# Graph network with relation-masked attention: middle graphs written out, one flag load per graph ahead of attention, two banks for the P times V sums

### What does this kernel compute?

```python
# layer 0: two graph attentions, then layernorm, feed-forward (512, relu), layernorm
Wh = h @ W
e = leaky_relu(Wh @ a[:F] + swapaxes(Wh @ a[F:], 1, 2), 0.2)
h = softmax(where(adj > 0, e, NEG), axis=1) @ Wh          # twice, with W1/a1 and W2/a2
# layer 1: 8 heads of 16, four relations
attn = softmax(q @ k.T / sqrt(16), axis=-1)
for r in range(4):
    out = out + einsum('bhij,bhjd->bhid', attn * (adj == r), src @ Wv[r] + bv[r])
x = ln(src + out @ Wo + bo); return ln(x + gelu(x @ W1 + b1) @ W2 + b2)
```

### What was edited?

The five passes of the loop are written out on all five engines. ScalarE and VectorE load the flag once per graph, before the first step of attention; TensorE loads it once, at score tick 58. The branches after the halves stay, and use the register. TensorE waits for the copy to U only inside the general path. The four sums of a graph alternate between pv and a third bank, ms[2], so that a sum waits for the copy of the sum two before it.

```diff
+        def out_bank(gi):
+            return (pv, ms[2])[gi % 2]
...
-            with sp.Fori(0, B - 3) as c:
-                main((c, 1), True, True, True)
+            for c in range(B - 3):
+                main((0, c + 1), True, True, True)
...
-                nc.scalar.copy(U[:, gi, :], pv[:, :]).then_inc(sems["u_ready"], 1)
+                nc.scalar.copy(U[:, gi, :], out_bank(gi)[:, :]).then_inc(sems["u_ready"], 1)
...
+                act.wait_ge(*at("flag_ready", b, 1))
+                act.sem_inc(flag_seen, 1)
+                flag = act.value_load(FLAG[0:1, 0:1], min_val=0, max_val=1)
                 side = gat_of((gat, pre, val, post), b, has_gat)
                 for n in range(ATT):
...
                         output_out(b, n + 1, has_post)
-                        act.wait_ge(*at("flag_ready", b, 1))
-                        act.sem_inc(flag_seen, 1)
-                        flag = act.value_load(FLAG[0:1, 0:1], min_val=0, max_val=1)
                         with act.If(flag == 1):
...
                 dve.wait_ge(*at("m1_ready", b, NT))
+                dve.wait_ge(*at("flag_ready", b, 1))
+                dve.sem_inc(flag_seen, 1)
+                flag = dve.value_load(FLAG[0:1, 0:1], min_val=0, max_val=1)
...
                         dve.wait_ge(*at("u_ready", b, 2 * g + 2))
-                        dve.wait_ge(*at("flag_ready", b, 1))
-                        dve.sem_inc(flag_seen, 1)
-                        flag = dve.value_load(FLAG[0:1, 0:1], min_val=0, max_val=1)
                         with dve.If(flag == 1):
...
-                    ins = nc.tensor.matmul(pv[32 * x:32 * x + 32, :], v_of(t, w, 4 * g + x), exps[:, x, :],
+                    ins = nc.tensor.matmul(out_bank(n // NT)[32 * x:32 * x + 32, :], v_of(t, w, 4 * g + x), exps[:, x, :],
...
-                elif t == 0:
-                    pe.wait_ge(*at("u_ready", b, gi))
+                elif t == 0 and gi >= 2:
+                    pe.wait_ge(*at("u_ready", b, gi - 1))
...
+                    if tick == FLAG_TICK + 4:
+                        pe.wait_ge(*at("flag_ready", b, 1))
+                        pe.sem_inc(flag_seen, 1)
+                        flag = pe.value_load(FLAG[0:1, 0:1], min_val=0, max_val=1)
                     next(side, None)
...
                         gather(b, n)
                         g = n // (2 * NT)
-                        pe.wait_ge(*at("u_ready", b, 2 * g + 2))
-                        pe.wait_ge(*at("flag_ready", b, 1))
-                        pe.sem_inc(flag_seen, 1)
-                        flag = pe.value_load(FLAG[0:1, 0:1], min_val=0, max_val=1)
                         with pe.If(flag == 1):
+                            pe.wait_ge(*at("u_ready", b, 2 * g + 2))
                             with pe.Fori(0, NT) as tt:
```

More of the change, by code:

```diff
@@ L535, in _ @@
             main((0, 0), False, True, True)
-            with pool.Fori(0, B - 3) as c:
-                main((c, 1), True, True, True)
+            for c in range(B - 3):
+                main((0, c + 1), True, True, True)
             main((0, B - 2), True, True, False)
@@ L770, in _ @@
             main((0, 0), False, True, True)
-            with act.Fori(0, B - 3) as c:
-                main((c, 1), True, True, True)
+            for c in range(B - 3):
+                main((0, c + 1), True, True, True)
             main((0, B - 2), True, True, False)
@@ L1053, in _ @@
             main((0, 0), False, True, True)
-            with dve.Fori(0, B - 3) as c:
-                main((c, 1), True, True, True)
+            for c in range(B - 3):
+                main((0, c + 1), True, True, True)
             main((0, B - 2), True, True, False)
@@ L1387, in _ @@
             main((0, 0), False, True, True)
-            with pe.Fori(0, B - 3) as c:
-                main((c, 1), True, True, True)
+            for c in range(B - 3):
+                main((0, c + 1), True, True, True)
             main((0, B - 2), True, True, False)
```

### Where does the old version spend its time?

The page is one execution under the profiler, slowest core; times in us unless marked ns, Lnnn a source line. Parts: engine busy times, 40 slices in busy tenths (PEclk is TensorE's granted clock), DMA queues, the critical chain, the costliest instruction groups (busy, mean ns, idle before and its releaser), DMA issues.

```text
span 2312.2 us, 28449 instructions
## 1 busy us (share of the span) xinstructions
PE 1978.8 (86%) x9176; PEld 779.3 (34%) x9176; DVE 1752.0 (76%) x2088; ACT 1110.2 (48%) x1521; POOL 413.7 (18%) x159
## 2 busy tenths in 40 slices
PE   3676888898988988988898888989898998988997
PEld 1333322253224432244232542225322442243233
DVE  6575987888876778867878788777887778778761
ACT  2343446543653445635455345544465454633552
POOL 0002700064001610035100550006400130012000
PEclk8788879997998979989799888999899997988887
DMA  3115302141022300232020420213102210231000
GB/s 117 37 46 98 112 1 37 31 107 47 1 37 66 100 21 1 37 92 84 10 37 5 107 74 1 37 43 96 46 2 37 47 46 10 37 55 46 1 1 9
DMA packets 37756, 105.29 MB, mean 46 GB/s; under 512 B 5904, under 2 KB 6288, under 8 KB 37456
## 3 DMA queue, kind: packets, MB, share of 16 engines
q1 hardware_dynamic: 37584, 103.12, 18.4%
HBM read 73.35 MB, written 4.19 MB: 34 GB/s over the span
## 4 chain that ended last, share of the span: by engine, by line
issue 54%; PE 19%; POOL 11%; DVE 7%; DMA 6%; ACT 2%; POOLq 0%; DVEq 0%; SPq 0%; ACTq 0%
POOL NM L522 7%; PE pv L1301 6%; DMA AN<-in_adjT 6%; PE st L1293 4%; POOL M L515 3%; DVE MX L1005 3%; PE ms L1229 2%; PE st L1264 1%; DVE PM L1030 1%; DVE LP L879 1%; DVE LP L888 1%; PE ms L1165 1%; POOL PT L489 1%; PE ms L1209 1%; PE ms L1116 1%
## 5 line engine op out<-in xcount | busy, mean ns | idle before, releaser
L1030 DVE TENSOR_TENSOR PM<-PT,M 128x1024 f32<-128x1024 f32 x512 | 602.9, 1221 | 209.3 <-ACT PT L746 208.1
L1005 DVE TENSOR_REDUCE MX<-st 128x1 f32<-128x1024 f32 x512 | 609.0, 1219 | 159.8 <-PE st L1264 157.9
L746 ACT ACTIVATE PT<-st 128x1024 f32<-128x1024 f32 x512 | 496.2, 1020 | 292.1 <-PE st L1293 292.1
L1264 PE MATMUL st<-KS,QS 96*128 96x512 bf16 x1024 | 359.7, 455 | 127.7 <-DVE MX L1005 51.6
L489 POOL TENSOR_TENSOR PT<-PT,POW 128x8 f32<-128x8 f32 x32 | 59.0, 1844 | 1683.4 <-DVE PT L803 1683.4
L1293 PE MATMUL st<-QS,KS 99*128 99x512 bf16 x1024 | 298.2, 415 | 27.8 <-issue 20.0
L1301 PE MATMUL pv<-PM,VV 128*32 128x512 f32 x2048 | 276.0, 612 | 45.7 <-DVE PM L1030 45.7
L1229 PE MATMUL ms<-LP,WHS 128*128 128x512 f32 x512 | 251.9, 618 | 60.4 <-DVE WHS L898 59.1
L1301 PE MATMUL pv<-PT,VV 128*32 128x512 f32 x2048 | 278.5, 616 | 0.0
L654 ACT ACTIVATE LP<-LP,LMIN 128x1024 f32<-128x1024 f32 x128 | 147.0, 1149 | 181.9 <-DVE LMIN L888 181.9
L1264 PEld LDWEIGHTS st<-KS,QS 96*128 96x128 bf16 x1024 | 93.2, 108 | 374.0 <-DVE MX L1005 190.3
(11 more groups left out here) (146 smaller groups left out, 1806.9 us busy)
## 6 DMA issues: line engine op xcount, KB each, us to landing
AN<-in_adjT SPq DMA_DIRECT2D x64, 512.0 KB, 3.5
AM<-in_adjT SPq DMA_DIRECT2D x64, 512.0 KB, 3.4
QS<-QP SPq DMA_DIRECT2D x96, 128.0 KB, 5.3
KS<-QP SPq DMA_DIRECT2D x96, 128.0 KB, 5.5
XT<-in_xT SPq DMA_DIRECT2D x8, 512.0 KB, 3.6
out_T<-PM SPq DMA_DIRECT2D x8, 512.0 KB, 2.6
MAT<-in_mats SPq DMA_DIRECT2D x1, 1280.0 KB, 5.5
QS<-CR SPq DMA_DIRECT2D x48, 8.0 KB
```

What stands on the lines that cost most here:

```text
L746: nc.scalar.activation(PT[:, n % 3, 2 * pr:2 * pr + 2, :], st[pr][:, :, :], ACT.Exp).then_inc(sems["p_ready"], 1)
L1005: nc.vector.reduce_max(MX[:, g, t, h:h + 1], st[tick % 2][:, :, :].rearrange("p a n -> p (a n)"), AX.X).then_inc(sems["mx_read"], 1)
L1030: nc.vector.tensor_tensor(PM[:, n % 2, 2 * pr:2 * pr + 2, :], PT[:, n % 3, 2 * pr:2 * pr + 2, :], M1[:, t:t + 1, hs(it)].to_broadcast([P, ...
L1264: ins = nc.tensor.matmul(st[tick % 2][:, half, :], QS[0:KROWS, h, t * P:(t + 1) * P], KS[0:KROWS, h, hs(half)], start=True, stop=True)
```

### How long did it take before?

| | before |
|---|---|
| median of 3 runs | 2308.93 us (2307.37 to 2314.61) |
| profiled execution, span | 2312.2 us |
| TensorE matmul busy | 1978.8 us (86%) |
| VectorE busy | 1752.0 us (76%) |
| ScalarE busy | 1110.2 us (48%) |
| instructions executed | 28449 |
| instruction queues moved | 1.51 MB and 0.66 MB |
| 32 copies of pv to U | 562 to 586 ns each |

### What was predicted before the run?

The prediction took hand-overs between halves and graphs, where TensorE stands still, to bound the kernel. Saving 25 us at the jumps and 22 on the flag, less 4 for the moved load, gave 43 us: 2266 us, range 2246 to 2286.

### Did it help?

The edit saved 3.1% of the run time.

| | before | after |
|---|---|---|
| median | 2309.32 us (2307.37 to 2314.61) | 2238.58 us (2236.53 to 2248.11) |
| ratio, 95% interval | | 0.9693 [0.9668, 0.9718] |
| profiled execution, span | 2312.2 us | 2238.6 us |
| TensorE matmul busy | 1978.8 us | 1938.3 us |
| mean granted TensorE clock | 0.887 | 0.908 |

The change took off 70.7 us, 3.1%, more than the range 2246 to 2286 us allowed. TensorE is busy 40 us less for the same 9176 matmuls. Its clock has two levels, 1.2 and 2.4 GHz; the profile gives the mean as a share of the upper one.

The account below looks back on a forecast made before the run.

Parts of the forecast that it names:

- The flag in the middle of a graph: Between a graph's two halves of attention: copy wait, flag load, branch and issue; 1.3 us saved at each of eight middles.
- a risk that takes back: On TensorE after the change: being busier, it could be granted a lower clock, giving part back; no size given.
- The jump: At the loop's four back edges between graphs: writing the loop out saves 21 us, taken as 25 with other engines' late return.
- The forecast's floor of 5.2 us a jump: At each back edge: TensorE's wait before the next graph's scores falls to about 2.7 us; four times 5.2, 21 us.
- The flag at the ends: Between one graph's attention and the next: flag load and wait for the copy gone, 1.7 us saved at seven ends.
- The banks: At the P times V sums: alternating banks gives almost nothing, as TensorE waited for copies only 3.2 us in all.
- TensorE's load among the ticks: In the score ticks: the flag load moved there costs TensorE perhaps 0.5 us a graph, 4 us.
- The way it might have been slower: In the written-out loop: five graphs stall twice for late instructions, 52 us against 43 saved, about 2318 us; slower 0.03.

### Why the kernel got faster, and why by more than forecast

The main cause is TensorE's own wait for the copy and its flag load after each half of a graph's attention: with these two put back alone into the changed kernel, it took 2277.4 us instead of 2238.6, 38.8 of the 70.7 us. The second cause is the loop: written out alone, it took the kernel before from 2310.2 to 2280.6 us, 29.6 us. The direction and both hand-overs were forecast; that the clock behind them counts as much was not.

**The flag in the middle of a graph: forecast 1.3 us each, measured 3.1 to 4.0, 28.4 us in all.** This is the step that failed. It priced the hand-over from one half's last products to the next half's first exponential, and put what follows at nothing. The hand-over itself fell by 1.7 to 2.2 us a graph (in graph 1 from 3.08 to 1.37), 15.1 us in all eight against 10.4 forecast. The other 13.3 us came behind it: after TensorE's 2.4 to 2.7 us of idle time its clock fell, and from the first exponential to the next copy it took 1.4 to 2.0 us longer than after the change. With useless matmuls put into the wait of the kernel before, these parts of the eight graphs fell from 292.3 to 279.4 us, close to the 278.9 after the change, while the hand-over itself was longer than before (in graph 6 by 1.62 us). In another run with fewer of them the clock held in some graphs and not in others, and behind hand-overs of the same length the same code took 41.56 us at a granted clock of 1.00 and 43.25 at 0.92. The forecast named the clock only as a risk that takes back. In the middles it gave: the granted clock of these stretches rose from between 0.88 and 0.96 to 1.00.

The Trainium skill, page "TensorE: Matmul & The Clock Gate", section "Loop structure matters more than you think", says that long waits which leave TensorE idle let its clock fall, so that the matmuls behind them run slowly. The traces agree, with waits shorter than in its example: in graph 6 of the kernel before, four score matmuls took 1.79 us behind 2.37 us of idle time (first line), and after the change 1.04 (second line). In four of the eight graphs before, the first four still took 1.02 to 1.03 us, and the clock fell within the next 3 us.

```profile
1991.67 1.79 PE L1293 MATMUL st<-QS,KS 99*128 99x512 bf16 x4 [2.37 <-issue]
1931.29 1.04 PE L1297 MATMUL st<-QS,KS 99*128 99x512 bf16 x4
```

**Both sides of the hand-over had to be cleared.** With TensorE's load moved ahead but those of VectorE and ScalarE left after each half, the kernel took 2260.4 us; with theirs moved and TensorE's left, 2277.4 us, about what the written-out loop gives alone (2280.6). The exponential needs the scores, for which TensorE's load counts, and the release of the half, for which VectorE's counts. TensorE's came last before; once it is gone VectorE's comes last. ScalarE's load was put back together with VectorE's, so its share is not shown.

**The jump: forecast 25 us, measured 34.2 us in four stretches and 29.6 us in the median.** The forecast's floor of 5.2 us a jump was TensorE's idle time, and that was right: 8.12 us over one jump, 2.48 with the loop written out, and 22.2 us for the four hand-overs. It put 4 us on what comes behind, as other engines return late; there it was 12.1 us. Useless matmuls in the wait at the jumps, with two more in each middle, brought back 7.5 of these, or 5.3 against a run that had such matmuls in the middles alone; at the first jump it was 2.66 us, with the granted clock of that part at 0.95 instead of 0.91. So about half of the 12.1 us can be put down to the clock; the rest stays open.

The Trainium skill, page "Runtime: NRT & Kernel Launch", section "Instruction fetch mechanics", says that a taken branch out of the instructions at hand makes the engine wait for a fetch. The traces agree in that 5.64 us of idle time went with the first jump, and that the two instruction queues moved 1.68 MB instead of 2.17 with the loop written out, but none shows the fetch itself as what is waited for. The Trainium skill, page "Advanced Engine Details and Errata", section "Control Flow Timing", gives about 51 ns for a branch. With 5.64 us here, the jump's cost is not the branch alone.

**The flag at the ends: forecast 1.7 us at seven ends, 12 us; measured 4.8 us.** TensorE's 2.3 to 2.5 us of idle time went there too, more than forecast. But against the kernel with only the loop written out the stretches to the next graph's first copy changed by -2.5 to +0.7 us. Here the forecast's risk, a clock that takes time back, seems to have come true in part. Within these stretches the clock fell to its lower level during the next graph's scores in both kernels, and its mean was lower after the change in four of the seven. The stretch from graph 0's last copy to graph 1's first in the kernel with only the loop written out, and the same after the change (start:end, length; busy time and count of PE, PEld, DVE, ACT, POOL; granted clock; DMA share, GB/s):

```profile
460.21:618.79 158.58, 139.51 (x600) 63.98 (x601) 130.40 (x150) 74.86 (x109) 58.87 (x20) 0.90 0.25 67
456.75:615.39 158.64, 144.00 (x600) 66.26 (x599) 130.36 (x150) 74.86 (x110) 58.87 (x20) 0.87 0.24 67
```

And from graph 1 to graph 2 after the change:

```profile
719.24:875.50 156.26, 139.55 (x600) 63.85 (x599) 130.18 (x150) 74.86 (x110) 58.86 (x20) 0.90 0.25 68
```

The same 600 matmuls took 4.5 us more at 0.87 than at 0.90. Where the clock was 0.90 after the change the stretch took 156.26 us, and the gain of the hand-over was kept; where it was 0.87, in the four others of this kind, it took 158.2 to 158.7. That the clock is the cause is not shown: no run sets it apart in this stage, with the loop alone written out these stretches took 158.6 to 158.8 us at 0.88 to 0.90, and the last of the seven stretches came out 0.7 us longer at a clock no lower (0.85 against 0.83).

**The banks: forecast almost nothing, measured nothing.** With all sums back in one bank the changed kernel took 2239.7 us. TensorE's weight loads then waited for copies 5.4 us longer in all, and it did not show in the time.

**TensorE's load among the ticks: forecast 0.5 us a graph.** The half of the score ticks in which it lies took 52.6 us in the mean of graphs 1 to 6, against 52.2 with the loop alone written out. In the two graphs in which the clock of the stretch was highest (0.89 and 0.90) it took 51.7 us, so a cost of 0.5 us doesn't show; the scatter between graphs, 51.7 to 53.2, is larger than it.

**The way it might have been slower** was instructions of the written-out code that arrive late. Nothing of it showed: with the loop alone written out, the five graphs ran at the pace of those that were straight code before, and 24415 instructions were executed instead of 28449.

### What carries over to other kernels?

A wait of a few microseconds in which TensorE does nothing can cost more than its length: look at the granted clock and at the length of the same matmuls behind it, and add that to the price. After a wait is removed the clock may be lower elsewhere, as it was here in four stretches between graphs, so compare whole stretches and not only the hand-over. A register load or a jump that stands between two stages should move to where its result is known early; but find all engines whose control work lies on the hand-over, since clearing one only shows the next. In a kernel with a long loop body, compare a pass reached over the jump with one reached in straight code in the same trace: that difference is what writing the loop out can bring.

### Unexpected about the hardware

An idle time of TensorE of 2.4 to 2.7 us was followed by the lower clock level in all eight middles of the kernel before. Its length alone doesn't decide: between graphs, with only the loop written out, the first four score matmuls behind 2.31 to 2.48 us of idle time took 1.02 us at six of seven ends, the length at the upper level. When most of the idle time in the middle was filled the outcome differed from graph to graph: with 1.9 us of it filled by useless matmuls, the stretches behind the middles of the eight graphs had clocks of 1.00 once, 0.96 once and 0.92 to 0.94 six times, in one execution of one kernel.

A jump back has no fixed price. With useless matmuls in the middles alone and the jumps left as they were, TensorE stood still for 6.4 to 6.7 us at the four jumps, against 7.7 to 8.1 in the kernel before.

The written-out code executed 4034 instructions fewer than the loop (28449 against 24415), with the same number of matmuls and of operations on VectorE and ScalarE; the profile doesn't list which ones. A loop pass thus carried some 800 instructions which straight code does without.
